# Clock-keeping products of TensorE in float32r, 36 and 3, in place of fp32, 11 and 1

### What does this kernel compute?

```python
x = _layernorm(x + _L0_attn_ref(x, qkv_w, proj_w, alpha_log, beta_log))
x = _layernorm(x + _L0_xattn_ref(x, ctx_768, g_x, b_x, g_c, b_c, Wq, Wk, Wv, Wo))
#   cn = layer_norm(context) * g_c + b_c;  k = cn @ Wk;  v = cn @ Wv
#   attn = softmax(q @ k.T * scale);  out = (attn @ v) @ Wo
x = _layernorm(x + _L0_ffn_ref(x, gate_w, w_up, w_down, sg_gate, sg_up, sg_down))
```

### What does the change do?

The identity is also kept rounded to float32r, by a ScalarE copy that stands first in that engine's order, and the clock-keeping products read this copy. Their number goes from 11 to 36 at the start and from 1 to 3 ahead of each of the twelve groups. At the start TensorE waits for the copy and no longer for GpSimd alone.

```diff
-WARM_UP = 11
-FILL = 1
+WARM_UP = 36
+FILL = 3
...
+        ident_r = sb("ident_r", [P, P], F32R)
...
+            def round_ident():
+
+                act.wait_ge(pool_const, 1)
+                act.copy(ident_r[:, :], ident[:, :]).then_inc(ident_r_ready, 1)
...
                 at, once = turns(i)
+                once(-5, round_ident)
                 at(0, keep_v)
...
                 for n in range(products):
-                    mm(b1[:, 0:P], ident[:, :], ident[:, :])
-
-            pe.wait_ge(pool_const, 1)
+                    mm(b1[:, 0:P], ident_r[:, :], ident_r[:, :])
+
+            pe.wait_ge(ident_r_ready, 1)
             keep_clock(WARM_UP)
```

More of the change, by code:

```diff
@@ L228, in decoder_layer @@
         xT_loaded, x_loaded, stored = sem("xT_loaded"), sem("x_loaded"), sem("stored")
-        pool_const, sp_exp, sp_abs = sem("pool_const"), sem("sp_exp"), sem("sp_abs")
+        pool_const, ident_r_ready, sp_exp, sp_abs = sem("pool_const"), sem("ident_r_ready"), sem("sp_exp"), sem("sp_abs")
         cvar_ready, crstd_ready, cnorm_ready = sem("cvar_ready"), sem("crstd_ready"), sem("cnorm_ready")
```

### What does the profiler show before the change?

One profiled execution on the slowest core, in us unless ns is written; L12 is line 12 of the kernel. 1 busy time (PEld: TensorE's weight loads), 2 busy tenths in 40 slices (PEclk: granted clock), 3 DMA queues, 4 the chain that ended last, 5 costly groups with the idle time before them and its releaser, 6 DMA issues.

```text
span 195.6 us, 3891 instructions
## 1 busy us (share of the span) xinstructions
PE 180.3 (92%) x1188; PEld 159.5 (82%) x1188; DVE 142.5 (73%) x490; ACT 126.7 (65%) x508; POOL 114.0 (58%) x203
## 2 busy tenths in 40 slices
PE   6899989886979999999999999999999998999691
PEld 6797778774869989989899899889889888987580
DVE  2865773965796898699679967986898686575642
ACT  2238336966875797589659957975897479354240
POOL 3629868578859657774785588558657424130101
PEclk9999999998799999999999999999999999999998
DMA  4996000000000000000000000000000000000000
GB/s 117 335 412 265 3 15 0 2 18 0 0 0 17 0 2 2 17 0 0 3 27 0 3 17 27 0 0 5 13 2 5 9 4 0 3 13 0 0 15 15
DMA packets 3790, 6.69 MB, mean 34 GB/s; under 512 B 556, under 2 KB 2553, under 8 KB 3769
## 3 DMA queue, kind: packets, MB, share of 16 engines
q1 hardware_dynamic: 3624, 6.42, 9.5%
q10 hardware_dynamic: 144, 0.02, 0.1%
HBM read 5.91 MB, written 0.52 MB: 33 GB/s over the span
## 4 chain that ended last, share of the span: by engine, by line
PE 79%; DVE 8%; ACT 4%; DMA 4%; issue 2%; POOL 1%; SPq 1%; POOLq 0%; DVEq 0%
PE c L696 23%; PE b L696 18%; PE y L696 14%; PE c L892 6%; PE aS L696 5%; PE b L837 5%; PE aM L696 5%; DMA wv_sb<-in_wv 4%; ACT probs L585 2%; PE b L856 1%; DVE hid L1185 1%; DVE o_in L1084 1%; SPq L313 1%; ACT hT L628 1%; ACT th L620 1%
## 5 line engine op out<-in xcount | busy, mean ns | idle before, releaser
L585 ACT ACTIVATE probs<-b,top 128x77 f32<-128x77 f32 x128 | 40.2, 351 | 0.8 <-DVE top L1127 0.8
L446 POOL TENSOR_TENSOR probs<-probs,rden 128x462 f32<-128x462 f32 (+1 forms) x24 | 21.0, 875 | 24.2 <-DVE rden L1133 24.2
L696 PE MATMUL y<-wdown_sb,hT 128*128 128x128 f32 x224 | 32.9, 278 | 0.0
L628 ACT COPY hT<-c 128x384 f32<-128x384 f32 (+1 forms) x40 | 18.7, 466 | 21.1 <-PE c L892 21.1
L696 PEld LDWEIGHTS y<-wdown_sb,hT 128*128 128x128 f32 x224 | 29.8, 191 | 1.5
L585 ACT ACTIVATION_READ_ACCUMULATOR probs<-b,top 128x1 f32 x128 | 29.6, 232 | 0.0
L696 PE MATMUL c<-wup_high,x2T_high 128*128 128x384 f32 x72 | 28.0, 389 | 1.2 <-ACT hT L628 1.0
L620 ACT ACTIVATE th<-c 128x192 f32<-128x192 f32 x72 | 25.2, 352 | 6.0 <-PE c L696 5.4
L1177 DVE SCALAR_TENSOR_TENSOR act_g<-th,c 128x192 f32<-128x192 f32 x72 | 23.4, 342 | 6.6 <-ACT th L620 6.5
L696 PE MATMUL c<-wup_low,x2T_high 128*128 128x384 f32 x72 | 24.4, 339 | 0.0
L1185 DVE SCALAR_TENSOR_TENSOR hid<-act_g,comb,c 128x192 f32<-128x192 f32 x64 | 24.1, 407 | 0.4
(11 more groups left out here) (173 smaller groups left out, 411.9 us busy)
## 6 DMA issues: line engine op xcount, KB each, us to landing
wup_sb<-in_wup SPq DMA_DIRECT2D x3, 576.0 KB, 10.1
wdown_sb<-in_wdown SPq DMA_DIRECT2D x1, 896.0 KB, 12.8
q_sb<-in_q SPq DMA_DIRECT2D x1, 581.0 KB, 6.1
wo_sb<-in_wo SPq DMA_DIRECT2D x1, 512.0 KB, 7.7
x_sb<-in_x SPq DMA_DIRECT2D x1, 512.0 KB, 8.5
out<-out_sb SPq DMA_DIRECT2D x8, 64.0 KB, 1.6
xTt<-in_xT SPq DMA_DIRECT2D x7, 64.0 KB, 2.3
k_sb<-in_k SPq DMA_DIRECT2D x1, 384.8 KB, 4.9
```

What stands on the lines that cost most here:

```text
L446: pool.tensor_tensor(w, w, rden[:, h0:h1].unsqueeze(2).to_broadcast([P, h1 - h0, S]), ALU.mult).then_inc(p_ready, 1)
L585: last = act.activation(probs[:, h * S:(h + 1) * S], (b0, b1, b0)[g][:, (h - h0) * S:(h - h0 + 1) * S], ACT.Exp, bias=top[:, h:h + 1], acc ...
L628: act.copy(hT[:, p, 0:w], c[2 * p % 3][:, 0:w]).then_inc(hT_ready, 1)
L696: return pe.matmul(ps, lhsT, rhs, start=start, stop=stop)
```

### How long did it take before?

| what | before |
|---|---|
| time, median of 3 runs | 201.19 us (197.63 to 204.88) |
| the profiled execution: its time, its span | 197.39 us, 195.6 us |
| granted clock of TensorE over the span | 0.989 |
| busy: TensorE, VectorE, ScalarE, GpSimd | 180.3, 142.5, 126.7, 114.0 us |
| clock-keeping products (46 records) | 10.1 us busy |
| chain that ended last, by engine | PE 79%, DVE 8%, ACT 4%, DMA 4% |

### Did it help?

Run time went up by 3.4%.

The changed kernel takes 204.59 us (202.78 to 212.66) against 201.19 us; the ratio is 1.0343 (95% interval 1.031 to 1.0375): slower. In some executions of all these kernels, the one before too, TensorE's clock falls for a long stretch in the middle of the first tiles (a granted clock of 0.50 from about 30 to 45 us where a trace shows it); the ratios leave those executions out, and of an experiment whose profile shows it only the start is read. The profiled execution took 202.78 us, its span is 201.1 us, 5.5 us more than before.

A forecast was written before the change was run, and what follows sets the result against it. Bound by the wv transfer until 9.58 us, then mostly TensorE to about 33 us. Fills gain 0.4 us, the start loses 0 to 0.5 us, a sum within half a microsecond of zero: 200.8 us, range 197 to 205.5 us.

The forecast's parts named there:

- The price of a narrow product: A float32r product of 128 columns takes about 0.06 us; at the start, at low clock, 0.11 to 0.13 us.
- The clock: At the start, TensorE's clock was expected to rise at about the same moment as before; no size given.
- The fills: Ahead of the twelve groups, each fill gains about 0.03 us, at most 0.1 us: 0.4 us over twelve.
- The later begin: At the start, products wait for ScalarE to round the identity and begin near 2.8 us instead of 1.58 us.
- The wait for the transfer of wv: At TensorE's key products, up to 0.3 us of the start's delay vanishes in the wait for wv.
- The way named to a slower time: Narrow float32r products cost 0.22 us: fills 0.44 us more each, start ends near 12 us, about 211 us; slower chance 0.22.

### Why was the prediction wrong?

**The main cause.** The kernel is slower because 36 float32r products of 128 columns at the start take 7.7 us instead of the 4.9 us of 11 fp32 ones, begin 1.29 us later, and leave TensorE's clock low. The sixteen passes for the keys then run at 0.267 us each instead of 0.13 to 0.14 us, until 15.9 us. With this start alone and the old fills the kernel is at 1.0313 (1.0283 to 1.0343) of the time before, of the 1.0343 of the whole change; with no products at the start and the new fills it is at 1.0113 (1.006 to 1.0167). In the profiles, up to the group behind the last fill, 6.43 us are lost: 1.29 us by the later begin, 2.87 us by the longer start, 1.44 us by the late clock, net of a wait that fell away, and 0.83 us by the fills.

**The price of a narrow product, the first step that failed.** It was taken in proportion to a float32r product of 308 columns, 0.06 us, and 0.11 to 0.13 us at the low clock, so that the start would end at 6.7 to 7.4 us. It measured 0.215 us at the low clock and 0.11 us at the high one, and the start ended at 10.60 us. Doubling the columns to 256 cost nothing at the low clock, so from 256 columns down to 128 nothing is saved: there is a floor. Proportion from 308 columns, which lie above it, can't show it. Each product brings a load of 128 x 128 weights of its own; whether that load is the floor was not tried. The high-clock price stands in a fill of the changed kernel (timeline of TensorE, the first one of the fill and all three):

```profile
23.54 0.22 PE L703 MATMUL b<-ident_r 128*128 128x128 f32 x1
...
23.54 0.45 PE L703 MATMUL b<-ident_r 128*128 128x128 f32 x3
```

Two more products make it longer by 0.45 - 0.22 = 0.23 us, some 0.11 us each. The Trainium skill, "TensorE: Matmul & The Clock Gate", section "Wait — 56ns, not 53.3ns?", gives the distance of two back-to-back matmuls as their columns divided by the clock, 106.7 ns for 128 columns at 1.2 GHz; an estimate by that is 3.8 us for 36. The trace doesn't agree for these products, which took 0.215 us.

**The clock, the second step that failed.** "I expect the clock to rise at about the same moment" was said without a row. Before, it had risen by 7.47 us; after, only at about 15.9 us. TensorE was busy without a gap from 2.87 to 10.80 us and yet stayed at the level of 1.2 GHz. With 18 fp32 products (36 passes) begun at the same moment the rate doubled soon after 6 us; with 36 float32r products of 256 columns it had nearly doubled by 8 us; with 22 float32r products of 128 columns it had not when the keys began at 8.65 us. So it was neither the moment of the start, nor its length, nor float32r as such. The clock came late behind float32r products of 128 columns, and also with no products at the start, where the keys began at 7.10 us and the rise came between 11.88 and 13.18 us. Whether the narrow products do anything for the clock isn't shown; why it does not rise behind them was not tried. The same page of the Trainium skill, section "Part 1: The HAM clock gate (the "warmup" mystery)", has the clock follow how busy the engine has been of late. The busy time in these profiles doesn't tell fp32 from float32r products of 128 columns: it was full with either.

**The fills, wrong in sign and small.** They were to gain 0.03 us each and lost 0.07 us, 0.83 us in all. From the start of the product ahead of the first fill to that of the group behind it the trace shows 0.58 us before, 0.65 us with three float32r products, and 0.54 us with two in place of three. So float32r itself did save some 0.04 us, and the third product, at 0.11 us where 0.06 us was foreseen, cost more than that.

**What held.** The later begin was foretold at 2.8 us and came at 2.87 us, for the reason given, the table load and the rounding on ScalarE. The wait for the transfer of wv did vanish, and hid its 0.27 us. That 204.59 us lies between the 197 and 205.5 us named is owed to the spread of the runs, which set that width, and not to the sum.

**The way named to a slower time** had the direction and half of the reason: a narrow product priced like fp32. It took the price of a whole fp32 product, 0.22 us at the high clock, where it is that of one pass, 0.11 us; so its fills (0.44 us more each) and its 211 us were too high, and it did not have the clock in it. Its end of the start "near 12 us" doesn't follow from its price either: 36 at 0.22 us from 2.8 us end at 10.7 us. That this is close to the 10.60 us measured is luck, as 0.22 us happens to be the price of one pass at the low clock.

### What carries over to other kernels?

Before products are made narrower or changed in type to do the same job cheaper, measure one of the very shape: extrapolating from wider ones misses a floor. For products that only keep the clock, read from the distance of the starts behind them whether they do; here a full busy time did not say so. And make what they wait for ready early: here a copy behind a table load made them begin 1.29 us later.

### What was not expected of the hardware?

- A float32r product of 128 columns takes as long as one of 256 at the low clock, 0.215 us with 128; in the same microsecond, 6 to 7 us, seven of either were under way.
- TensorE stayed at its low level (1.2 GHz) through 7.9 us of uninterrupted float32r products of 128 columns.
- Without any products at the start the kernel was only 1.1% slower than the one before (1.0113, 1.006 to 1.0167), though it has the dearer fills too: the fp32 start of the kernel before, 4.9 us of TensorE's work, is worth about that at most.
